# Order of the first loads, spreading of the experts' weights, and place of the scan's joining step in a transformer-block kernel on eight cores

**Profiler page.** The page is one execution under the profiler, slowest core; times in us unless marked ns, Lnnn a source line. Parts: engine busy times, 40 slices in busy tenths (PEclk is TensorE's granted clock), DMA queues, the critical chain, the costliest instruction groups (busy, mean ns, idle before and its releaser), DMA issues.

```text
span 2719.6 us, 31986 instructions; the slowest of 8 cores (2712.1 to 2719.6 us)
## 1 busy us (share of the span) xinstructions
PE 2638.9 (97%) x13340; PEld 1221.8 (45%) x13340; DVE 704.6 (26%) x781; ACT 402.4 (15%) x449; POOL 152.0 (6%) x283
## 2 busy tenths in 40 slices
PE   5899988999999999999999999999999999999999
PEld 3544444434444444444444444444444444444454
DVE  6510134435566402301300310220230131031023
ACT  4512333311113210010001001001001000100100
POOL 1000000000000000000000000000000000000000
PEclk9899999999999999999999999999999999999999
DMA  9330122322212223113213213212311321321488
GB/s 227 101 59 1 22 42 44 57 84 39 38 33 32 47 37 56 24 32 58 35 24 59 39 20 55 39 24 37 56 24 32 58 35 24 58 39 20 62 226 300
DMA packets 59354, 156.32 MB, mean 57 GB/s; under 512 B 9552, under 2 KB 15696, under 8 KB 56656
## 3 DMA queue, kind: packets, MB, share of 16 engines
q0 software_dynamic: 41504, 95.47, 22.2%
q1 hardware_dynamic: 17712, 58.81, 6.6%
HBM read 228.75 MB, written 20.97 MB: 92 GB/s over the span
## 4 chain that ended last, share of the span: by engine, by line
PE 91%; DMA 4%; issue 2%; DVE 2%; ACT 1%; SPq 0%; DVEq 0%; POOL 0%; ACTq 0%; POOLq 0%
PE pt_b L899 16%; PE pt_a L899 16%; PE pt_b L917 14%; PE pt_a L917 14%; PE pt_a L662 7%; PE pt_a L836 4%; PE pt_b L836 4%; PE pt_b L812 3%; DMA bufB<-x 3%; PE pt_a L859 2%; PE pt_b L859 2%; PE pt_a L776 1%; DMA pool<-in_w_p 1%; PE pt_b L946 1%; PE pt_a L946 1%
## 5 line engine op out<-in xcount | busy, mean ns | idle before, releaser
L899 PE MATMUL pt_b<-bufB,pool 128*128 128x512 bf16 x2048 | 447.3, 379 | 0.0
L899 PE MATMUL pt_a<-bufB,pool 128*128 128x512 bf16 x2048 | 447.2, 379 | 0.0
L917 PE MATMUL pt_b<-pool 128*128 128x512 bf16 x1792 | 395.9, 379 | 0.0
L917 PE MATMUL pt_a<-pool 128*128 128x512 bf16 x1792 | 395.9, 379 | 0.0
L1165 DVE TENSOR_TENSOR bufA<-pt_a,bufA 128x2048 bf16<-128x2048 f32 x48 | 110.0, 2291 | 884.5 <-PE pt_a L917 884.5
L899 PEld LDWEIGHTS pt_a<-bufB,pool 128*128 128x128 bf16 x2048 | 200.3, 98 | 241.7
L899 PEld LDWEIGHTS pt_b<-bufB,pool 128*128 128x128 bf16 x2048 | 200.0, 98 | 242.1
L917 PEld LDWEIGHTS pt_b<-pool 128*128 128x128 bf16 x1792 | 175.3, 98 | 211.5
L917 PEld LDWEIGHTS pt_a<-pool 128*128 128x128 bf16 x1792 | 175.0, 98 | 211.8
L662 PE MATMUL pt_a<-bufA,pool 128*128 128x512 bf16 x1024 | 232.2, 388 | 1.6 <-DVE pool L1055 1.3
L1285 ACT ACTIVATE pool<-pt_a,b_c 128x2048 bf16<-128x2048 f32 x32 | 62.9, 1967 | 1141.5 <-PE pt_a L899 1141.4
(11 more groups left out here) (186 smaller groups left out, 1626.5 us busy)
## 6 DMA issues: line engine op xcount, KB each, us to landing
pool<-w_p POOLq DMA_DIRECT2D x64, 512.0 KB, 5.0
pool<-w_p POOLq DMA_DIRECT2D x112, 256.0 KB, 3.6
pool<-x SPq DMA_DIRECT2D x16, 1024.0 KB, 10.6
bufB<-x SPq DMA_DIRECT2D x32, 512.0 KB, 17.3
out<-bufB SPq DMA_DIRECT2D x32, 512.0 KB, 16.4
pool<-in_w_p POOLq DMA_DIRECT2D x16, 512.0 KB, 7.2
pool<-out_w_p POOLq DMA_DIRECT2D x16, 512.0 KB, 5.0
pool<-wa_p POOLq DMA_DIRECT2D x16, 256.0 KB, 6.7
```

The costliest lines, as they stand in the source:

```text
L899: i = e.matmul(pt[mh % 2][:, g * SEG:(g + 1) * SEG], w1sl(mh)[:, k * 128:(k + 1) * 128], B(k, g * SEG, (g + 1) * SEG), start=(k == 0), sto ...
L917: i = e.matmul(pt[m % 2][:, g * SEG:(g + 1) * SEG], w2ring(n)[:, k * 128:(k + 1) * 128], pool2[:, k * D + g * SEG:k * D + (g + 1) * SEG], ...
```

**Starting point.**

- median of 3 runs: 2719.76 us (2719.26 to 2794.53)
- profiled execution: time, and span of its slowest core: 2721.1 us, 2719.6 us
- PE busy (matmuls): 2638.9 us, 97% of the span
- VectorE busy: 704.6 us, 26%
- ScalarE busy: 402.4 us, 15%
- GpSimd busy: 152.0 us, 6%
- granted TensorE clock, all cores: 0.995 to 0.996

**Task.**

```python
xn = _layernorm(x)                                   # per core: 2048 tokens x 2048
# branch 1: state-space block
h = (layernorm(xn) * ln1_w + ln1_b) @ in_w + in_b    # 16 heads of 128
h_t = A h_{t-1} + Bm u_t ; y_t = Cm h_t + Dm u_t     # scan over 2048 tokens, per head
y = y @ out_w + out_b
a = xn + y
a = a + gelu(layernorm(a) @ w1 + b1) @ w2 + b2       # hidden 8192
# branch 2: 8 experts of rank 128, the best 2 per token
combine = top-2 of softmax(xn/|xn| @ router_w), normalized
f = sum_e combine[:, e] * (xn @ Wa[e] @ Wb[e])
out = x + a + f
```

**Modification.** It does three things.

1. The 16 x loads and the first 8 in_w loads are put in one sequence, in the order of the scheduler. Load n is issued when load n-2 has landed. Before, x loads waited only for their buffer, and in_w load m for x tile m+1. The load of ln1_w comes first, and VectorE's 16 scalings that make `ln1w_full` come ahead of the first statistics.
2. The spread combine weights no longer come from `cbbc` matmuls and copies. The 9 x 2048 table `cb9` is stored to DRAM once, and each 128 x 512 tile is loaded from there with a source of partition stride 0, four buffers deep. The last row (`is2_bc`) is loaded the same way after the last group. The selection matrix, its GpSimd set-up and the `is2` steps are gone.
3. The scan's `sc` steps each come one slot later: `sc 0` two slots behind `w`.

```diff
+def load_order():
+    loads = [("xload", 0), ("xload", 1), ("xload", 2)]
+    for k in range(8):
+        loads += [("wload", k)] + ([("xload", k + 3)] if k < 7 else [])
+    return loads + [("xload", t) for t in range(10, NT)] + [("wload", m) for m in range(8, NT)]
...
-    yield 0.22, [("cbbc", 0)]
     for n in range(32):
         for k2 in range(8):
-            if k2 == 4 and n < 31:
-                yield 0.22, [("cbbc", n + 1)]
             yield 0.44, [("wam", n, k2)]
         yield 0.0, [("waev", n)]
-    for g in range(NSEG):
-        yield 0.22, [("is2", g)]
...
         put(b, 0.88, "w", h)
-        put(b + 1, 0.2, "sc", h, 0)
+        put(b + 2, 0.2, "sc", h, 0)
         for k in range(7):
-            put(b + 2 + k, 0.07, "sc", h, k + 1)
-        put(b + 9, 0.4, "sc", h, 8)
+            put(b + 3 + k, 0.07, "sc", h, k + 1)
+        put(b + 10, 0.4, "sc", h, 8)
...
+    def landed(e, st):
+        n = LOADS.index(st)
+        if 2 <= n < 24:
+            kind, i = LOADS[n - 2]
+            if kind == "xload":
+                e.wait_ge(s[f"xld{i % 4}"], 16 * (i // 4 + 1))
+            else:
+                e.wait_ge(s[f"wld{i % 2}"], 16 * (i // 2 + 1))
...
     def sync(e):
+        e.dma_start(out=ln1w_c[:, :], in_=d_ln1w[:, :]).then_inc(s["cl"], 16)
         for st in HEAD:
             if st[0] == "xload":
                 t = st[1]
+                landed(e, st)
                 if t >= 4:
...
+        e.wait_ge(s["v_cb8"], 2)
+        e.dma_start(out=d_cb[:, :], in_=cb9[0:9, :]).then_inc(s["cbs"], 16)
+        def spread(n):
+            src = bass.AP(d_cb.tensor, (n // 4) * T_TOK + (n % 4) * SEG, [[0, 128], [1, SEG]])
+            e.dma_start(out=cbbc(n % 4), in_=src).then_inc(s[f"cbl{n % 4}"], 16)
+        e.wait_ge(s["cbs"], 16)
+        for n in range(4):
+            spread(n)
+        for n in range(32):
+            e.wait_ge(s["v_wa"], n + 1)
+            e.dma_start(out=d_rsp[:, n * SEG:(n + 1) * SEG],
+                        in_=stg(n)).then_inc(s[f"qr{n % 2}"], 16)
+            if n < 28:
+                spread(n + 4)
+        e.wait_ge(s["p_wa"], 32)
+        e.dma_start(out=is2_bc, in_=bass.AP(d_cb.tensor, 8 * T_TOK, [[0, 128], [1, T_TOK]])
+                    ).then_inc(s["isl"], 16)
...
     def gpsimd(e):
             if st[0] == "wload":
...
-                if m < 8:
-                    t = min(m + 1, 15)
-                    e.wait_ge(s[f"xld{t % 4}"], 16 * (t // 4 + 1))
+                landed(e, st)
...
     def vector(e):
+        e.wait_ge(s["cl"], 16)
+        for k in range(NT):
+            e.tensor_scalar(ln1w_full[:, k * 128:(k + 1) * 128], ones_row128[:, :],
+                            ln1w_c[:, k:k + 1], None, ALU.mult).then_inc(s["v_lwf"], 1)
...
                 e.wait_ge(s["p_wa"], n + 1)
+                e.wait_ge(s[f"cbl{g}"], 16 * (n // 4 + 1))
                 if n >= 2:
                     e.wait_ge(s[f"qr{g % 2}"], 16 * (n // 2))
                 e.tensor_tensor(stg(g), waps(g), cbbc(g), ALU.mult).then_inc(s["v_wa"], 1)
...
-        e.wait_ge(s["a_is2"], 4)
+        e.wait_ge(s["isl"], 16)
...
     def scalar(e):
-            elif st[0] == "cbbc":
-                n = st[1]
-                e.wait_ge(s["p_cb"], n + 1)
-                if n >= 2:
-                    e.wait_ge(s["v_wa"], n - 1)
-                e.activation(cbbc(n % 4), waps(n % 4), AF.Copy).then_inc(s["a_cb"], 1)
```

More of the change, by code:

```diff
@@ L29 @@
 SEMS = (
-    "cq", "cg", "xld0", "xld1", "xld2", "xld3", "wld0", "wld1",
+    "cl", "cq", "cg", "xld0", "xld1", "xld2", "xld3", "wld0", "wld1",
     "mt0", "mt1", "wal0", "wal1", "wal2", "wal3",
-    "qr0", "qr1", "ql", "ow0", "ow1", "wbl0", "wbl1", "w1l0", "w1l1",
+    "cbs", "cbl0", "cbl1", "cbl2", "cbl3", "isl", "qr0", "qr1", "ql", "ow0", "ow1", "wbl0", "wbl1", "w1l0", "w1l1",
     "w2r0", "w2r1", "w2r2", "w2r3", "w2f0", "w2f1",
@@ L36 @@
     "qo0", "qo1", "qo2", "qo3", "qo4", "qo5",
-    "g_sel", "g_ident",
+    "g_ident",
     "v_const", "v_lwf", "v_st", "v_nb", "v_tr", "v_rt", "v_lg", "v_comb",
@@ L43 @@
     "v_f",
[L45 to L49, removed]
+    "a_ln", "a_rs", "a_norm", "a_tr", "a_rt",  "a_u", "a_pp",
+    "a_w", "a_y", "a_xq", "a_ms", "a_ln2", "a_rs2", "a_x", "a_h",
+    "p_tr", "p_rt", "p_pre", "p_u", "p_pp", "p_w", "p_sc", "p_y",
+    "p_cbt", "p_wa", "p_z", "p_st", "p_e",
     "p_h", "p_o", "p_f",
 )
+def load_order():
[3 more added lines that the diff above has]
+    return loads + [("xload", t) for t in range(10, NT)] + [("wload", m) for m in range(8, NT)]
 def head_order():
@@ L60, in add @@
         dur[step], eng[step], dep[step], rank[step] = us, engine, deps, pr
[L62 to L65, removed]
+    loads = load_order()
     for n, st in enumerate(loads):
@@ L216, in build_program @@
     d_rsp = nc.dram_tensor("r_spill", [128, 8 * D], BF16).ap()
+    d_cb = nc.dram_tensor("cb_spill", [9, T_TOK], BF16).ap()
     es = ExitStack()
@@ L229, in build_program @@
     cb9 = pool1[0:9, 13568:15616]
-    sel9 = sbt("sel9", [9, 9 * 128], BF16)
     ctm = sbt("ctm", [128, NT * 9], F32)
@@ L392, in cbbc @@
     def cbbc(g):
-        return pool1[:, 11520 + (g % 2) * 512:12032 + (g % 2) * 512]
+        c = 11520 + g * 512 if g < 2 else 15360 + g * 512
+        return pool1[:, c:c + 512]
     def stg(g):
@@ L460, in B @@
         return bufB[:, k * D + c0:k * D + c1]
+    LOADS = load_order()
+    def landed(e, st):
[6 more added lines that the diff above has]
+                e.wait_ge(s[f"wld{i % 2}"], 16 * (i // 2 + 1))
     def sync(e):
+        e.dma_start(out=ln1w_c[:, :], in_=d_ln1w[:, :]).then_inc(s["cl"], 16)
         for st in HEAD:
@@ L472, in sync @@
                 if t == 1:
-                    for dst, src in ((ln1w_c, d_ln1w), (ln2w_c, d_ln2w), (ln2b_c, d_ln2b),
+                    for dst, src in ((ln2w_c, d_ln2w), (ln2b_c, d_ln2b),
                                      (inb_c, d_inb), (b1_c, d_b1), (outb_c, d_outbp),
@@ L505, in gpsimd @@
         e.dma_start(out=rwb[:, :], in_=d_rw.rearrange("p k e -> p (k e)")).then_inc(s["cg"], 16)
[L506 to L514, removed]
         e.memset(ident_b[:, :], 0.0).then_inc(s["g_ident"], 1)
@@ L791, in tensor @@
                 i.then_inc(s["p_cbt"], 1)
-            elif st[0] == "cbbc":
-                n = st[1]
[L794 to L798, removed]
-                    e.wait_ge(s["v_wa"], n - 1)
-                e.matmul(waps(g), sel9[0:9, e_ * 128:(e_ + 1) * 128],
-                         cb9[0:9, g * SEG:(g + 1) * SEG], start=True, stop=True
-                         ).then_inc(s["p_cb"], 1)
             elif st[0] == "wam":
@@ L805, in tensor @@
                 e_, g = n // 4, n % 4
-                if k2 == 0:
-                    e.wait_ge(s["a_cb"], n + 1)
+                if n == 0 and k2 == 0:
+                    e.wait_ge(s["v_cb8"], 2)
+                elif n >= 2 and k2 == 0:
+                    e.wait_ge(s["v_wa"], n - 1)
                 if g == 0 and k2 in (0, 4):
@@ L815, in tensor @@
                     i.then_inc(s["p_wa"], 1)
[L816 to L823, removed]
         for m in range(NT):
@@ L829, in tensor @@
             if m == 1:
-                e.wait_ge(s["a_is2"], 4)
+                e.wait_ge(s["v_wa"], 32)
             if m >= 2:
@@ L956, in vector @@
             e.memset(cstf[:, i:i + 1], v).then_inc(s["v_const"], 1)
+        e.wait_ge(s["v_const"], 1)
+        e.wait_ge(s["cl"], 16)
+        for k in range(NT):
+            e.tensor_scalar(ln1w_full[:, k * 128:(k + 1) * 128], ones_row128[:, :],
+                            ln1w_c[:, k:k + 1], None, ALU.mult).then_inc(s["v_lwf"], 1)
         for st in HEAD:
@@ L1036, in vector @@
                 if m == 0:
-                    e.wait_ge(s["cq"], 112)
+                    e.wait_ge(s["cq"], 96)
                 e.wait_ge(s["p_pre"], m + 1)
@@ L1043, in vector @@
                 if m == 0:
[L1044 to L1048, removed]
                     e.wait_ge(s["v_lwf"], NT)
```

**Predicted.** TensorE was taken to bound the kernel (97% busy). Terms 12 + 8 + 1 + 11 - 3 = 29 us off 2719.8, taken as 27 since some waits return elsewhere: 2693 us, range 2678 to 2712.

**Effect.** Run time went down by 0.6%.

| | before | after |
|---|---|---|
| median | 2720.39 us (2719.26 to 3026.18, 5 runs) | 2705.44 us (2703.36 to 3136.06, 5 runs) |
| ratio to before | | 0.994, 95% interval 0.9926 to 0.9954 |
| spans of the eight cores, profiled execution | 2712.1 to 2719.6 us | 2691.8 to 2702.7 us |
| granted clock of the cores, mean | 0.995 to 0.996 | 0.993 to 0.996 |

By the medians the kernel became 15 us faster. The prediction was 2693 us, 27 us faster, in a range of 2678 to 2712.

The account below looks back on a forecast made before the run.

Parts of the forecast that it names:

- The head: First 600 us, PE idle while DMA engines are full: two loads at a time instead of four win an estimated 12 us.
- the first x lands some 8 us earlier: Start of the head: two loads, 2 MB at 246 GB/s, take about 8 us, not 16 for four.
- The spreading: Scan with the experts' first matmuls: 36 spreading matmuls go, 8 us, plus 1.0 us of wait before them.
- partly overlapped with neighbours: Spreading matmuls' row: 12.5 us busy for 32 overlaps in part with other matmuls, so 8 us counted for 36.
- The round trip through DRAM at the start: Before VectorE's first multiply: one trip costs an estimated 3 us; later loads run three units ahead.
- The second slot: Joining step's 48 matmuls, 14.2 us idle before them: a slot of about 1.3 us and fewer ScalarE copies close some 11.
- ScalarE's 32 copies held w up: Joining step: idle time is mostly for ScalarE's copy of w; ScalarE without 32 copies helps close some 11 us.
- Some waits return at other steps: Whole kernel, no step named: reason for taking 27 us off instead of the summed 29.
- The other side: First loads: gaps of an estimated 1.5 us at each of 24, 36 us, eat the 29; about 2727 us, no own chance.

**Why the prediction was right in its range and wrong in several of its steps.**

The forecast was 27 us less, 2693 us in a range of 2678 to 2712; measured were 15 us less, 2705.4 us. The range held, but two terms of the sum were off by 6 to 8 us, and the largest loss was not in it. The three parts measured apart give 3.2, 17.1 and 8.8 us, 29 together, as the forecast's sum had it; that is luck, as its terms were 12, 11 and 6. Stage times below are means of the eight cores; the scan stage goes from the first preparation matmul of the scan to the first matmul of the output projection, and PE is TensorE's matmuls.

**Main cause of the outcome.** The gain comes from the joining step's second slot: with that part alone the scan stage fell from 285.2 to 268.1 us and the kernel to 2705.4 us, no slower than with the whole change. Spreading by DRAM loads and the new load order, without the second slot, take 8.8 us off the scan (276.4 us). Together they give 269.8 us and not 259, since a wait of 11.5 us for the loads of the scan's matrices (`mats_p`, two heads at a time) comes up that neither has alone (1.5 and 0.9 us). When the preparation steps were moved four slots away from the load that they need, the wait went to 0.2 us, the scan to 258.4 us and the kernel to 2692.6 us. About half of those 11.4 us is net idle time (PE's waits in the scan fell by 5.9 us, as others grew); the rest fits a granted clock that no longer falls with the wait.

**The head, 12 us forecast, 3.6 measured (3.2 with the new load order alone).** The prediction let two loads at a time, instead of four, bring the first tile sooner; the failed step is "the first x lands some 8 us earlier". The row of 12.34 us of DMA from 6.18 us in the chain of waits was read as the first tile. It is the third: the small loads stand between the second and the third x load. The timeline of the kernel before shows that issue at 6.18 us, the first tile's statistics at 6.79 us and the third's at 18.68, just behind the landing at 18.52 (start us, us, engine, line; core 4):

```profile
6.18 27.31 SPq L470 DMA_DIRECT2D pool<-x  x6
...
6.79 2.47 DVE L965 BATCH_NORM_STATS2 stats<-pool 128x6 f32<-128x512 f32 x4 [5.45 <-DMA pool<-x]
...
18.68 2.47 DVE L965 BATCH_NORM_STATS2 stats<-pool 128x6 f32<-128x512 f32 x4 [1.85 <-DMA pool<-x]
```

and of the kernel after, the same core:

```profile
8.47 2.47 DVE L973 BATCH_NORM_STATS2 stats<-pool 128x6 f32<-128x512 f32 x4 [2.52 <-DMA pool<-x]
```

So there was no wait of 12 us for the first tile to take away. It is now worked on 1.7 us later; its load is issued 0.4 us later, behind that of ln1_w, and the rest of the delay isn't settled. What the new order did bring is 2.1 us to the first unit and 1.5 more until the scan. PE's wait for in_w shrank from 8.6 to 12.1 us a core to 6.5 at most, on the mean from 10.2 to 2.5. But its wait for ScalarE's normalization rose from 19.4 to 22.0 and that for the copies ahead of the routing matmuls from 3.8 to 6.2, so that all waits of the head fell by 2.6 us only, from 38.5 to 35.9. Closing one wait in the head opened the next. Most of the wait for the normalization could not be closed by this order at all: 13.8 to 15.5 us of it lie between the start and the first transposes, and these came later, 15.3 to 15.8.

**The spreading, 8 us of PE work and 1 us of wait less 3 us, so 6; measured 8.8 in the scan with the join not moved.** The prediction counted 8 us for 36 spreading matmuls, "partly overlapped with neighbours", though the row of 32 of them held 12.5 us busy. They cost that row almost whole. One of them in the kernel before, core 4:

```profile
347.33 0.59 PE L812 MATMUL pt_b<-bufA,pool 128*128 128x512 bf16 x2
347.86 0.38 PE L800 MATMUL pt_b<-pool,sel 9*128 9x512 bf16 x1
348.18 0.23 PE L756 MATMUL pt_b<-pool 128*128 128x128 bf16 x1
```

Neighbours of this size start 0.22 us apart. A spreading matmul starts 0.31 us behind the one before it, and the next one 0.32 behind it (medians, alike on all eight cores): 0.41 us more for each, 13 us for 32. Against that, with spreads by load and the join as before, the wait for the copy of w grew from 14.2 to 18.1 us, since the thinner slots leave less work in front of the joining step. The round trip through DRAM at the start, 3 us in the forecast, cost nothing that the waits show: on the slowest core PE waited 1.2 us in all before the experts' matmuls, for VectorE's copy of the table, and VectorE had no wait for a spread tile. It waited 8.3 us for the last row's load behind the scan, which PE didn't feel: the rest took 2127.7 us, against 2127.2.

**The second slot, 11 us forecast, 17.1 measured alone.** The mechanism was right: with the joining steps one slot later, the 14.2 us of idle time before them went to 0.3 on core 4. The reason that ScalarE's 32 copies held w up was wrong: without them, and with the joining step right behind w, the wait was 18.1 us. It is the distance in the order that removes it. The term was too small since a wait costs more than the idle time in its row, which counts from the modelled end of the matmul before. Counted from start to start of PE's matmuls, less the time of their columns (0.21 us for 512), the joining steps' 48 matmuls had 16.9 us lost before them in the kernel before and 0.4 with their shift alone, on the mean of the cores; what the other steps gained and lost about cancels.

**What was left out: the wait for the matrices, 11.5 us.** "Some waits return at other steps" stood in the prediction with 2 us, and no load was named. The rows for it were there to be had: a load of 4.6 us, issued at joining step 8, with some 7 us of PE work before its first user. The change cut that work from both sides, to 4.9 us, and put the spreading loads beside the matrices'. With 28 of the 32 left out (the groups then use the first four tiles) the wait fell to 4.9 us and the kernel to 2696.1 us, 0.990 of the kernel before.

That loads from different issuing engines run on the same 16 DMA engines and interleave is what the Trainium skill says in "DMA: Bandwidth & Descriptors", section "Issuing engines are not separate DMA queues". Here SyncE issued the spreads and GpSimd the matrices, and the traces agree: the matrices' load had a median of 4.6 us on the slowest core before and 5.4 after, and at worst 9.5 on any core, against 7.9; with 28 of the 32 spreading loads left out it had 4.3 to 4.5, and at worst 6.1. The rule in its section "Rules for kernel authors", to issue early and wait late, is the cure that the run with the preparation four slots later shows at work: the loads still take 4.5 to 5.9 us by each core's median, and PE's wait for them is 0.2 us on the mean.

**The other side** that the prediction named, gaps between loads two at a time that cost up to 36 us, did not show: with the new load order alone the kernel took 2717.2 us, no longer than before (ratio 0.999, 0.9979 to 1.0).

**What to carry to other kernels.**

When a change moves a step or thins the work in an ordered schedule, list for every load nearby the distance between what frees its buffer and its first user, in time, and compare it with the landing time in the trace plus a margin for the longest one: the median was 5.4 us, the longest 9.5. Two changes can each be harmless and cross that threshold together, so measure them alone and in pairs. And before a chain's DMA row is put to a tile, look at the issue times: with several loads in flight on one queue the chain's row need not be the first.

**What the runs showed of the hardware.**

A wait of PE costs more than its length when the granted clock, the share of full speed that TensorE gets, falls with it. In the kernel after, core 4, PE's rows around the longest wait:

```profile
404.15 1.02 PE L823 MATMUL pt_b<-bufA,pool 128*128 128x512 bf16 x4
...
416.31 0.27 PE L710 MATMUL pt_a<-pool 128*128 128x128 bf16 x1 [5.58 <-DMA pool<-mats_p]
...
416.69 1.91 PE L823 MATMUL pt_b<-bufA,pool 128*128 128x512 bf16 x4
...
419.95 1.03 PE L823 MATMUL pt_b<-bufA,pool 128*128 128x512 bf16 x4
```

After 5.58 us of idling four matmuls of the same group take 1.91 us instead of 1.02. From 416.5 to 418.5 us the granted clock is 0.50, the lower level of 1.2 GHz, and at 419.95 us such four take 1.03 us again, at the upper one of 2.4. The windows from 400 to 450 us show it in the granted clock (the number before the DMA share), for core 4 after and core 4 with the preparation four slots later:

```profile
400.00:450.00 50.00, 39.75 (x240) 19.55 (x243) 17.93 (x44) 13.12 (x25) 5.00 (x8) 0.93 0.37 56
```

```profile
400.00:450.00 50.00, 45.82 (x290) 22.72 (x292) 22.32 (x54) 16.41 (x30) 4.99 (x8) 1.00 0.42 69
```

The spread between the cores goes with it. From 350 to 550 us, core 5 had 0.93 in two of four windows of 50 us, waited 14.7 us for the matrices in all and had a scan of 276.0 us; core 2 never fell below 0.97 there, waited 9.1 us and took 266.1 us. The waits differ by 5.6 us, the scans by 9.9. In the kernel before, all eight cores had 1.00 in these four windows. The window from 300 to 350 us says nothing here: it is at 0.90 to 0.97 on most cores of every kernel. The Trainium skill, "TensorE: Matmul & The Clock Gate", section "Part 1: The HAM clock gate", says that "the default state is throttled, and activity releases the throttle"; the rows above agree, with both levels and a fall behind a 5.58 us idle stretch.
